# Second experts scatter by marks; the last stage loads plainly and computes the shared expert

## The chip, the cores and the metric

The kernel runs on one core of a Trainium2 chip. The metric is the time of one execution on the device in microseconds, lower is better. All times of the trace come from one profiled execution.

## The reference

Four layers act on x of 8 x 256 tokens with 256 features, each as x = x + layer(layernorm(x)): causal attention A (32 heads of 8, 8 key heads), a mixture of experts (FFN), latent attention B (16 heads), and the same FFN with the same weights a second time. The FFN is what the change touches:

```python
h = _rmsnorm(hidden_states, norm_w)             # hidden_states is the layernormed x
scores = softmax(x @ gate_w.T)                  # 32 experts
topk_w, topk_ids = top_k(scores, 4); topk_w /= topk_w.sum()
# tokens in order of expert; expert e holds up to C = 2*N//E = 512 of them, the others are dropped
buf[sorted_eid, pos] = x[tok]
g, u = split(einsum('ech,ehf->ecf', buf, w13)); eo = einsum('eci,eih->ech', silu(g) * u, w2)
out_slots = eo[sorted_eid, pos]                 # a dropped place reads what lies at its expert's last
routed[tok] += out_slots * flat_w[order]
shared = silu(x @ shared_gate_w) * (x @ shared_up_w) @ shared_down_w
out = residual + routed + shared
```

There are 2048 tokens, so 8192 pairs of token and choice.

## The kernel before

Everything is float32 but parts of attention A. x lies in SBUF (`g.x`, 16 tiles of 128 tokens x 256) all the time. Five stages follow one another, each a block in which the five engines run their own lists and wait for each other by semaphores: `attention_a`, `ffn_experts` "f1", `attention_b`, `ffn_experts` "f2", `combine_and_store`. Within a block the order of every engine is written out by hand: attention B runs steps t from -3 to 9, with 16 units v in each, one head of one batch per unit, and `SLOTS_OF` names the side work of a unit and `BEHIND` the batch that it belongs to.

A `Router` runs beside each attention, some steps behind it. For a batch of two tiles it makes the normed rows `xin`, turns them on TensorE ("Rt", copied to `xin_t` by ScalarE), multiplies them with 288 columns of weights ("G0", "G1", lines 408 to 412: 128 of the shared gate, 32 of the router, 128 of the shared up), picks four experts per token on VectorE (`choose`, `mark`, `count`, `run_on`), finds each token's place in its expert with a product ("P", lines 417 and 418, which also turns the shared activation, line 420), computes the slot (`locate`, `slots`) and sends each row to four slots of `slots_in` in device memory: 8 indirect DMAs per batch on GpSimd (`send`, line 390). The shared expert runs here too: tanh on ScalarE (438), two products on VectorE (343, 347), the product with w_down ("D", line 425), and the addition to x (450). Then GpSimd still has the layer's roots (`layer_root`, `rms_root`), the scaling of half of the probabilities (line 1204) and the gathers of the first experts' results (`gather`, line 1197).

`Route` then counts the blocks of 128 rows that the experts use, with two tables: which expert owns a block, and where its rows lie.

`ffn_experts` runs over 96 blocks. SP loads the 128 rows of a block (line 1588) into a ring of 8 and stores the result (1592), alternately; TensorE turns them (`turn`, 1616), multiplies with w13 (`gate_up`, 1625) and w2 (`down`, 1633); ScalarE copies and takes silu; VectorE copies the expert's weights (`stage_weights`, 1676), multiplies (`activate`, 1682) and moves the result out (`move_out`, 1687). In the first 19 blocks VectorE also turns every slot into the row of `results` it will have (`relocate`, 1693 to 1698). The reload of half of w2, which attention B used as scratch, is issued by SP at the end of attention B (1189).

`combine_and_store`: GpSimd gathers 128 rows of `results` for each of 16 tiles and 4 choices (line 1740), VectorE multiplies each by its weight and adds it to x (1752), SP stores x by batches (1777).

## Time and profile before

| | |
|---|---|
| three runs | 1318.77, 1324.37, 1322.74 us; median 1322.74 |
| the profiled execution | 1318.07 us, of which the span of the trace 1316.4 |
| busy: TensorE, VectorE, ScalarE, GpSimd | 1065.1, 842.2, 672.2, 580.3 us |
| attention A | 0 to 390.8 us |
| first experts | 390.8 to 549.5 |
| attention B, with its tail from 1028 | 549.5 to 1070.4 |
| second experts | 1070.4 to 1225.3 |
| last stage, after a hand-over of 3.0 | 1228.3 to 1316.4 |

The stages were told apart by the first and last instruction of each stage's lines. Shares of the whole span say little here, because the stages have different bounds; each is to be read alone. A matmul of float32 shows as two records, a transpose as one. The durations of TensorE's records overlap, and so do VectorE's at their ends: what one takes of its engine is the distance from its start to the next start, where the engine doesn't idle.

### The profile page before, as it was taken

What the parts mean: (1) busy time and instruction counts of PE and PEld (TensorE: products, weight loads), DVE (VectorE), ACT (ScalarE), POOL (GpSimd) and SP (SyncE); (2) the same over time, 40 slices, a digit from 0 to 9 for tenths busy, and PEclk for the clock granted to TensorE, in tenths of its full rate; (3) what the DMA queues carried; (4) which work ended last, traced back from release to release, by engine and by line L of the source; (5) the groups of instructions that cost most, each with busy time, mean ns of one, the idle gap of its engine ahead of it and who ended that gap; (6) DMA issues with size and microseconds to landing.
All of it is one profiled execution on the core that took longest, in us unless ns stands there. A gap on an engine that the chain in (4) does not pass through costs nothing. (4 is left out here: it accounts for less than half of the span.)

```text
span 1316.4 us, 23840 instructions
## 1 busy us (share of the span) xinstructions
PE 1065.1 (81%) x6796; PEld 791.6 (60%) x6796; DVE 842.2 (64%) x2524; ACT 672.2 (51%) x1891; POOL 580.3 (44%) x717
## 2 busy tenths in 40 slices
PE   4588999999639999867999999999999459999200
PEld 2344555554218999734767777777777349999100
DVE  4565788876437666447687887877765358666333
ACT  2155677776414444336677767777677224444000
POOL 3123467667660000145556767677457320000576
PEclk8688999999959999879999999999999769999655
DMA  3366765551527555311001111110000235555344
GB/s 111 86 204 198 236 188 156 147 165 38 172 89 248 175 169 173 117 51 33 13 21 33 38 41 37 37 45 33 13 22 33 96 100 161 177 172 166 100 124 124
DMA packets 117838, 142.85 MB, mean 109 GB/s; under 512 B 12896, under 2 KB 106736, under 8 KB 116560
## 3 DMA queue, kind: packets, MB, share of 16 engines
q1 hardware_dynamic: 78192, 77.99, 19.8%
q0 software_dynamic: 13376, 37.50, 9.1%
q10 hardware_dynamic: 26144, 25.86, 6.1%
q8 instruction: 58, 0.95, 0.3%
q14 instruction: 68, 0.56, 0.1%
HBM read 76.02 MB, written 65.14 MB: 107 GB/s over the span
## 5 line engine op out<-in xcount | busy, mean ns | idle before, releaser
L1625 PE MATMUL f_experts_ps_g<-f_experts_rows_t,f_experts_stage 128*128 128x128 f32 x1536 | 206.3, 278 | 0.3 <-issue 0.2
L1625 PEld LDWEIGHTS f_experts_ps_g<-f_experts_rows_t,f_experts_stage 128*128 128x128 f32 x1536 | 189.7, 194 | 1.1 <-issue 0.7
L1204 POOL TENSOR_SCALAR g_w<-g_w,b_share 128x256 f32<-128x256 f32 x128 | 133.2, 1041 | 115.3 <-DVE b_share L1478 113.3
L1344 ACT ACTIVATE g_w<-b_ps_s,b_peak 128x256 f32<-128x256 f32 x256 | 119.1, 471 | 108.6 <-DVE b_peak L1485 107.5
L947 DVE TENSOR_REDUCE a_row_max<-a_ps_m 128x2 bf16<-128x512 f32 (+1 forms) x192 | 129.6, 683 | 51.3 <-PE a_ps_m L719 50.3
L848 ACT ACTIVATE a_probs<-a_ps_s 128x512 f32<-128x512 f32 x192 | 113.7, 603 | 80.8 <-PE a_ps_s L687 80.4
L1197 POOL DMA_INDIRECT b_got<-results,g_slot_out x64 | 69.5, 1086 | 170.4 <-POOLq L136 157.6
L1740 POOL DMA_INDIRECT store_got<-results,g_slot_out x64 | 63.9, 999 | 179.9 <-PEq L1758 160.7
L1243 PE MATMUL b_ps_s<-b_k_t,b_weights_q_t 128*128 128x256 f32 x512 | 133.6, 383 | 0.0
L654 POOL TENSOR_SCALAR_AFFINE_SELECT a_probs<-a_probs 128x512 f32<-128x512 f32 x128 | 85.6, 676 | 106.3 <-ACT a_probs L848 105.7
L1651 ACT COPY f_experts_rows_t<-f_experts_ps_t 128x256 f32<-128x256 f32 x192 | 71.4, 372 | 105.1 <-PE f_experts_ps_t L1616 104.8
L1243 PEld LDWEIGHTS b_ps_s<-b_k_t,b_weights_q_t 128*128 128x128 f32 x512 | 93.5, 189 | 42.4 <-issue 28.8
L1485 DVE TENSOR_REDUCE b_peak<-b_ps_s 128x2 f32<-128x512 f32 x128 | 87.8, 686 | 48.7 <-PE b_ps_s L1243 48.6
L1633 PE MATMUL f_experts_ps_o<-g_w,f_experts_act_t 128*128 x384 | 115.2, 382 | 0.7 <-DVE f_experts_act_t L1682 0.7
L1682 DVE TENSOR_TENSOR f_experts_act_t<-f_experts_silu,f_experts_ps_g 128x128 f32<-128x128 f32 x192 | 55.1, 287 | 94.1 <-ACT f_experts_silu L1656 94.0
L1656 ACT ACTIVATE f_experts_silu<-f_experts_ps_g 128x128 f32<-128x128 f32 x192 | 53.2, 277 | 102.4 <-PE f_experts_ps_g L1625 102.4
L717 PE MATMUL a_ps_m<-a_k_t,g_w 72*128 72x128 bf16 (+1 forms) x512 | 79.3, 260 | 20.4 <-DMA g_w<-a_scratch 12.2
L1676 DVE COPY f_experts_stage<-g_w 128x512 f32 x192 | 80.3, 419 | 23.8 <-issue 20.4
L1616 PE MATMUL f_experts_ps_t<-g_consts,f_experts_rows 128*128 128x128 f32 x384 | 75.1, 278 | 20.7 <-DMA f_experts_rows<-slots_in 20.6
L687 PE MATMUL a_ps_s<-g_w,a_k_t 73*128 73x512 bf16 x192 | 75.4, 395 | 11.4 <-DMA g_w<-a_max_t 8.6
L390 POOL DMA_INDIRECT slots_in<-b_r_xin,b_r_slot_in x64 | 67.0, 1047 | 35.0 <-DVE b_r_slot_in L385 20.1
L1687 DVE COPY f_experts_res<-f_experts_ps_o 128x256 f32<-128x256 f32 x192 | 80.2, 418 | 1.6 <-PE f_experts_ps_o L1633 1.1
(298 smaller groups left out, 2343.4 us busy)
## 6 DMA issues: line engine op xcount, KB each, us to landing
f_experts_rows<-slots_in SPq DMA_DIRECT2D x192, 128.0 KB, 2.2
results<-f_experts_res SPq DMA_DIRECT2D x192, 128.0 KB, 1.9
slots_in<-a_zeros ACTq DMA_DIRECT2D x16, 1024.0 KB, 5.5
g_w<-a_scratch SPq DMA_DIRECT2D x48, 192.0 KB
g_w<-in_w ACTq DMA_DIRECT2D x4, 2048.0 KB, 9.4
g_w<-in_w SPq DMA_DIRECT2D x6, 1024.0 KB, 8.9
a_scratch<-a_parts_t SPq DMA_DIRECT2D x8, 512.0 KB, 3.3
a_k_t<-a_scratch SPq DMA_DIRECT2D x72, 32.0 KB
```

The costliest lines, as they stand in the source:

```text
L654: nc.gpsimd.affine_select(out=probs[:, v % PROBS], in_=probs[:, v % PROBS], compare_op=ALU.is_ge, fill=0.0, base=0, pattern=[[0, REP], [1, ...
L717: nc.tensor.matmul(bank[:, r], q_t[0:KROWS, b % 2, first + r, c * P:(c + 1) * P], k_t[0:KROWS, b % K_RING, group, 0:(c + 1) * P], start=(r ...
L848: nc.scalar.activation(probs[:, v % PROBS].rearrange("p r t -> p (r t)"), ps_s[:, v % 2], ACT.Exp, scale=float(DA) ** -0.5).then_inc(p_rea ...
L947: nc.vector.tensor_reduce(row_max[:, c, first:first + reps], ps_m[:, n % 2].rearrange("p (r s) -> p r s", s=(c + 1) * P), AX.X, ALU.max).t ...
L1204: nc.gpsimd.tensor_scalar(probs[:, n % PROBS, 0], probs[:, n % PROBS, 0], share[:, n % SMALL, 0:1], None, ALU.mult).then_inc(p_scaled, 1)
L1243: last = nc.tensor.matmul(ps_s[:, n % 2, c * T:(c + 1) * T], q_t[:, at(b, h), c], k_t[:, b % 2].rearrange("p c s -> p (c s)"), start=True, ...
L1344: last = nc.scalar.activation(probs[:, n % PROBS, c], ps_s[:, n % 2, c * T:(c + 1) * T], ACT.Exp, bias=peak[:, n % SMALL, c:c + 1], accum_ ...
L1485: nc.vector.tensor_reduce(peak[:, n % SMALL], ps_s[:, n % 2].rearrange("p (c s) -> p c s", c=2), AX.X, ALU.max, negate=True).then_inc(peak ...
L1625: last = nc.tensor.matmul(ps_g[:, j % 2, half * P:(half + 1) * P], stage[:, j % STAGES, k, half * INNER:(half + 1) * INNER], rows_t[:, j % ...
L1633: nc.tensor.matmul(ps_o[:, j % 2, 0:D], act_t[:, j % DEEP], g.w2[:, bass.ds(owner_of(j), 1), :].rearrange("p o f -> p (o f)"), start=True, ...
L1676: nc.vector.tensor_copy(stage[:, j % STAGES].rearrange("p k f -> p (k f)"), g.w13[:, bass.ds(owner, 1)].rearrange("p o k f -> p (o k f)")) ...
L1687: nc.vector.tensor_copy(res[:, j % RING], ps_o[:, j % 2, 0:D]).then_inc(res_ready, 1)
```

## The change

Attention A, the first experts and their gathers stay, but a row of `slots_in` gets 4 more columns (260 instead of 256). The memory is cleared with zeros and 65536 in the first of them, and the routes of the second experts send with a row as many marks as make their sum 4 x token + choice. The second experts add the marks up (`aim`, `aim_at`), and GpSimd scatters each result row to this place of a new tensor `chosen`; rows that hold no token have a mark beyond the bound and aren't written. The gathering last stage becomes a plain load. What a dropped choice needs (the result in its expert's last place) is kept apart: the last row of each block goes to `lasts`, VectorE works out each token's dropped weight per expert (`spread`), and the last stage adds it by a product. The shared expert leaves attention B: the turned rows go to device memory and come back during the second experts, and the last stage computes it from them.

```diff
@@ Router @@
+    def marks(self, k):
+        return 0
...
-            in_=self.xin[:, s, c], in_offset=None, bounds_check=E * CAP - 1, oob_is_err=False).then_inc(self.sent[s], 16)
+            in_=self.xin[:, s, c, 0:D + self.marks(k)], in_offset=None, bounds_check=E * CAP - 1, oob_is_err=False).then_inc(self.sent[s], 16)
@@ class DeferringRouter(Router), used by attention_b @@
+    WORK = ("Rt", "G", "P")
+    def marks(self, k):
+        return TOPK - k
...
+        self.nc.vector.tensor_scalar(xin[:, D:D + 1], self.g.const("marks"), float((b * 2 + c) * P * TOPK), None, ALU.add)
...
+        elif name == "G":
+            read(pe, ("Rt", b))
+            free(pe, (name, b))
+            for c in range(2):
+                for k in range(KD):
+                    last = nc.tensor.matmul(bank[:, c * E:(c + 1) * E], self.xin_t[:, k, c], g.w_gates[:, k, LOGIT_AT:LOGIT_AT + E],
+                                            start=(k == 0), stop=(k == KD - 1))
@@ attention_b @@
-    SLOTS_OF = {0: ("G1", "T"), ... 6: ("R2", "D"), ... 14: ("Rt", None), 15: ("G0", None)}
+    SLOTS_OF = {0: (None, "T"), ... 6: ("R2", None), ... 14: ("Rt", None), 15: ("G", None)}
...
         def _(sp):
+            sp.wait_ge(zeros_made, 1)
+            for b in range(B):
+                router.store_turned(sp, b, read)
+                if b < B // 2:
+                    read(sp, ("M4", b + 3))
+                    clear_chosen(sp, g, zeros, b * 2, cleared)
+                    clear_chosen(sp, g, zeros, b * 2 + 1, cleared)
             sp.wait_ge(weighed, B * GROUPS)
...
+            router.all_stored(sp)
+            sp.wait_ge(cleared, 16 * B)
...
-                    if v == 7 and 0 <= t - 2 < B:
-                        router.add_shared(dve, t - 2, ps_w[:, bank_of["D", t - 2]], left[bank_of["D", t - 2]])
...
-                            router.open_gate(dve)
...
-                            router.pass_up(dve)
@@ ffn_experts, with over and shared in the second experts @@
                 wait(sp, turned, j - RING + 1)
+                if over:
+                    wait(sp, marked, j - RING + 1)
...
+            def keep_last(j):
+                sp.wait_ge(res_ready, j + 1)
+                sp.dma_start(g.lasts[j:j + 1, :], res[P - 1:P, j % RING]).then_inc(kept[j % RING], 16)
...
+                if over and t == 2 * RING:
+                    shared.load(sp)
                 if t >= RING - 1:
-                    store(t - RING + 1)
+                    if over:
+                        keep_last(t - RING + 1)
+                    else:
+                        store(t - RING + 1)
...
+            def scatter(j):
+                pool.wait_ge(aimed, j + 1)
+                pool.wait_ge(res_ready, j + 1)
+                nc.gpsimd.indirect_dma_start(
+                    out=g.chosen, out_offset=bass.IndirectOffsetOnAxis(ap=target[:, j % RING], axis=0),
+                    in_=res[:, j % RING], in_offset=None, bounds_check=NTOK * TOPK - 1, oob_is_err=False).then_inc(stores[j % RING], 16)
...
+            def aim(j):
+                dve.wait_ge(loads[j % RING], 16 * (j // RING + 1))
+                wait(dve, stores[j % RING], 16 * (j // RING))
+                nc.vector.tensor_tensor(marks[:, j % RING], rows[:, j % RING, D:D + 2], rows[:, j % RING, D + 2:DW], ALU.add).then_inc(marked, 1)
+            def aim_at(j):
+                dve.wait_ge(marked, j + 1)
+                nc.vector.tensor_tensor(target[:, j % RING], marks[:, j % RING, 0:1], marks[:, j % RING, 1:2], ALU.add).then_inc(aimed, 1)
...
-                if 0 <= t < TILES + 3:
+                if over:
+                    if t >= 2:
+                        aim_at(t - 2)
+                    if 0 <= t - 1 < BLOCKS:
+                        aim(t - 1)
+                    if 0 <= t < TILES + 3:
+                        over.spread(dve, t)
+                elif 0 <= t < TILES + 3:
                     relocate(t)
@@ SharedExpert, in the last stage @@
+        for half, at in enumerate((GATE_AT, UP_AT)):
+            for k in range(KD):
+                last = self.nc.tensor.matmul(self.ps_g[:, b % 2, half * 2 * P:(half + 1) * 2 * P], self.g.w_gates[:, k, at:at + INNER],
+                                             self.xin_t[:, b, k], start=(k == 0), stop=(k == KD - 1))
...
+            self.nc.tensor.matmul(half, self.act[:, b % 2, c * P:(c + 1) * P], self.g.w_down[:], start=True, stop=False)
+            last = self.nc.tensor.matmul(half, over.share_t[:, b % 2, c * P:(c + 1) * P], over.lasts[:], start=False, stop=True)
@@ combine_and_store @@
+        def load(eng, b):
+            wait(eng, added, (b - AHEAD + 1) * 2 * TOPK)
+            eng.dma_start(got[:, b % AHEAD], g.chosen[b * T * TOPK:(b + 1) * T * TOPK].rearrange("(c p k) d -> p c k d", c=2, p=P)).then_inc(loaded[b % AHEAD], 16)
...
+            shared.multiply(dve, 0)
+            for b in range(B):
+                for k in range(TOPK):
+                    for c in range(2):
+                        combine(b, k, c)
+                if b + 1 < B:
+                    shared.multiply(dve, b + 1)
...
+                if b:
+                    shared.add(dve, b - 1)
+            shared.add(dve, B - 1)
```

`AHEAD` is 6. `over.spread` has four operations per tile: two of 128x128, a sum of 128x128 to 128x32, and one of 128x4. In the last stage TensorE goes through `over.turn` (two transposes), `shared.open` (four matmuls of 256 columns) and `shared.down` (four of 256) for each batch, ScalarE copies the turned shares and takes silu.

## Rows read from the trace of the kernel before

**Rows 1.** busy time by stretch: us, engines, PE clock, DMA share, GB/s

```profile
core 0: us, PE busy (x) PEld busy (x) DVE busy (x) ACT busy (x) POOL busy (x), PEclk, DMA share, GB/s
...
1070.40:1225.30 154.90, 151.82 (x1152) 140.61 (x1152) 102.42 (x352) 63.61 (x193) 0.00 (x0) 0.98 0.53 163
...
1228.30:1316.40 88.10, 0.00 (x0) 0.00 (x0) 31.01 (x64) 0.00 (x0) 63.90 (x64) 0.50 0.42 119
650.00:950.00 300.00, 292.14 (x1704) 223.41 (x1701) 235.18 (x740) 222.63 (x706) 199.00 (x220) 1.00 0.11 33
1105.00:1215.00 110.00, 110.00 (x855) 102.74 (x854) 68.75 (x214) 46.14 (x143) 0.00 (x0) 1.00 0.56 173
1031.00:1035.00 4.00, 0.00 (x0) 0.00 (x0) 1.63 (x5) 0.00 (x0) 2.08 (x3) 1.00 1.06 356
```

**Rows 2.** order of time: last store of the experts, first gather, two more

```profile
1225.28 0.32 SPq L1592 DMA_DIRECT2D results<-f_experts_res  x1
1228.27 1.07 POOL L1740 DMA_INDIRECT store_got<-results,g_slot_out  x1 [160.70 <-PEq L1758]
...
1237.48 1.00 POOL L1740 DMA_INDIRECT store_got<-results,g_slot_out  x1 [0.30 <-issue]
...
1238.79 0.99 POOL L1740 DMA_INDIRECT store_got<-results,g_slot_out  x1 [0.30 <-issue]
```

**Rows 3.** order of time, TensorE, in attention B

```profile
948.20 1.13 PE L425 MATMUL b_ps_w<-g_w_down,b_r_act_t 128*128 128x256 f32 x4
949.17 1.03 PE L1243 MATMUL b_ps_s<-b_k_t,b_weights_q_t 128*128 128x256 f32 x4
...
975.18 1.13 PE L412 MATMUL b_ps_w<-g_w_gates,b_r_xin_t 128*128 128x288 f32 x4
976.15 0.60 PE L1267 MATMUL b_ps_t<-g_consts,g_w 128*128 128x128 f32 x4
...
987.36 0.39 PE L420 MATMUL b_ps_w<-g_consts,b_r_act 128*128 128x128 f32 x2
987.58 0.60 PE L1267 MATMUL b_ps_t<-g_consts,g_w 128*128 128x128 f32 x4
```

**Rows 4.** order of time, VectorE, in attention B's tail

```profile
1042.78 0.88 DVE L331 SCALAR_TENSOR_TENSOR b_r_xin<-b_r_xin,b_r_rrms,g_norm_w 128x256 f32<-128x256 f32 x2 [10.08 <-POOL b_r_rrms L326]
...
1057.63 0.69 DVE L450 TENSOR_TENSOR g_x<-g_x,b_ps_w 128x512 f32<-128x512 f32 x1 [0.78 <-PE b_ps_w L425]
```

**Rows 5.** DMAs to landing: two kinds; w2's reload; the experts' row loads

```profile
out_x<-g_x SPq DMA_DIRECT2D x8, 256.0 KB, 3.0
...
slots_in<-b_r_xin,b_r_slot_in POOLq DMA_INDIRECT x64, 2.5
...
DMA to landing us min/median/max: 6.1/7.3/8.6
...
DMA to landing us min/median/max: 1.9/2.2/12.6
```

**Rows 6.** order of time, TensorE: attention B's tail, start of the second experts

```profile
1045.51 4.04 PE L412 MATMUL b_ps_w<-g_w_gates,b_r_xin_t 128*128 128x288 f32 x8 [0.68 <-ACT b_r_xin_t L434]
...
1073.68 1.91 PE L1625 MATMUL f_experts_ps_g<-f_experts_rows_t,f_experts_stage 128*128 128x128 f32 x8
...
1077.71 1.06 PE L1625 MATMUL f_experts_ps_g<-f_experts_rows_t,f_experts_stage 128*128 128x128 f32 x8
```

**Rows 7.** order of time, VectorE, in the second experts

```profile
1090.27 0.42 DVE L1676 COPY f_experts_stage<-g_w 128x512 f32 x1
...
1091.14 0.15 DVE L1698 TENSOR_TENSOR g_slot_out<-g_slot_out,f_experts_moved 128x4 uint32<-128x4 uint32 x1
...
1091.81 0.42 DVE L1676 COPY f_experts_stage<-g_w 128x512 f32 x1
...
1140.21 0.29 DVE L1682 TENSOR_TENSOR f_experts_act_t<-f_experts_silu,f_experts_ps_g 128x128 f32<-128x128 f32 x1 [0.59 <-ACT f_experts_silu L1656]
```

**Rows 8.** groups by line from 650 to 1000 us: the gathers beside attention B

```profile
L1197 POOL DMA_INDIRECT b_got<-results,g_slot_out x39 | 43.1, 1104 | 6.6 <-issue 6.5
```

324 lines of the change are left out of this document (253 added, 71 removed).

## The prediction

> **What bounds the kernel now.** I read the stages first. The kernel runs five one after the other: attention A, the first experts, attention B, the second experts, and the combining last stage. The table by stage [rows 1] shows three different limits in the three that the change touches. In attention B (650 to 950 us) TensorE is busy for 292.1 of 300 us, with VectorE at 235, ScalarE at 223 and GpSimd at 199: TensorE is the bound there, so work taken off it should be time. In the second experts TensorE is busy for all of 110 us between 1105 and 1215, VectorE for 69, ScalarE for 46, GpSimd for none, and the DMA engines for 0.56. In the last stage, 88.1 us long, TensorE and ScalarE do nothing, VectorE works 31 us, GpSimd 64, DMA 0.42.
>
> Then the order of time in the last stage [rows 2]: GpSimd starts a gather every 1.31 us, and there are 64 of them: 64 x 1.31 = 83.8 of the 88.1 us. So the stage is bound by the issuing of indirect DMAs on GpSimd, at a time when nothing else runs. The change moves this issuing under the experts and replaces it by eight plain loads.
>
> **Part 1, attention B.** Out go, for each of 8 batches: 256 of the 288 columns of the gate products, the two transposes of the shared activation, and the product with w_down. Starts to starts on TensorE [rows 3]: the w_down product holds it 0.97 us (948.20 to 949.17), each of the two gate products 0.97 (975.18 to 976.15), the transposes 0.22 (987.36 to 987.58, two records, so 0.11 a record). The new product G has 8 records of 32 columns. Below it is bounded by its columns, 32/288 of 1.93 = 0.21 us, above by 8 records at 0.11 = 0.88; I take 0.88, since the transposes' rate is that of a 128-wide weight load, and these loads stay. Saved: 0.97 + 0.22 + 1.93 - 0.88 = 2.24 us a batch. Six and a half batches pass while TensorE is the bound: 14.5 us, of which I take 14 (TensorE already idles 3% here). It could be 8 if the softmax chain takes up the room and 17 if G costs 0.21. VectorE loses two 256-wide products and a 512-wide addition of 0.69 us [rows 4], ScalarE five activations; both lie under TensorE and count for nothing. What is late next is VectorE, at 235 of 300.
>
> What this stage gains: SP, which was idle, stores the turned rows (8 x 256 KB) and clears 8 MB of the new tensor in four bursts of 2 MB. Nobody waits for SP but the end of the stage. The bursts fill the DMA engines as the reload of w2 does, at a share of 1.06 [rows 1], so each takes 6 to 7 us, and the sends and gathers that GpSimd issues meanwhile are held back; queued behind them on GpSimd is the scaling of probabilities, for which TensorE's turn waits. GpSimd has a third of its time free, so I cost this at 1 us, between 0 and 4. The reload of w2 now stands behind the last stored batch on SP, so it starts about 17 us later; it lands in 8.6 us [rows 5] and still ends before the sends do: nothing. The two 1-column additions on VectorE that make the marks: nothing.
>
> **Part 2, the tail of attention B.** The last batch's route is one chain with no other work. TensorE runs at the lower clock in it: the 8 gate records take 4.04 us [rows 6]; 8 of the new ones at twice 0.11 take 1.8, so 2.2 us come back. The transposes at that clock (0.4), the copy of the activation before the copy of the places, the second copy of gates and the addition of the shared expert bring another 1 to 2. I take 3.5 (2 to 6).
>
> **Part 3, the second experts.** One block takes 1.54 us. In the first 19 blocks VectorE is as full as TensorE: its stage copies start 1.54 us apart (1090.27 and 1091.81), with no idle between its operations [rows 7]. The old relocation (three 128-wide operations and a small one) is replaced by a spread of the same four sizes: nothing. New are two tiny additions per block that compute the target; the nearest row is the 4-wide addition at 0.15 us. In the first 19 blocks they have no cover: 0 to 0.30 a block, I take 0.15, so 19 x 0.15 = 2.9 us (0 to 5.7). Afterwards VectorE waits 0.59 us a block for ScalarE [rows 7], which covers them; if that cover went, 77 more blocks would cost up to 0.3 each.
>
> The scatter on GpSimd: the nearest rows are the gathers at a pace of 1.31 us [rows 2], and in attention B, next to a busy VectorE, 1.10 us instead of 1.00 in mean [rows 8], so 1.31 to 1.41 a block, under 1.54: hidden. The slot of results that it reads is wanted again 8 blocks later, 12 us; a scatter lands in 2.5 us [rows 5]. SP issues a 1 KB store where it issued 128 KB: its queue keeps its length, and the DMA engines get less, not more. The 2 MB load of turned rows at block 16 goes ahead of the next row loads on the same queue. At the full rate of 356 GB/s [rows 1] it is 6 us and its landing 8.6 [rows 5]; the row loads have a lead of 5 to 6 blocks, 8.5 us. In the first experts, where 4 MB of weights come at the start, a row load took up to 12.6 us instead of 2.2 [rows 5]. I cost it at 2 us, between 0 and 5.
>
> **Part 4, the hand-over.** 2.99 us lie between the last store's issue and the first gather [rows 2]. A scatter is issued (1.07) and lands (2.5), so 4.4: 1.4 more (0.5 to 2.5).
>
> **Part 5, the last stage.** VectorE: 64 products at 0.40 (two in 0.88 us, the last 0.48 long, [rows 4]), 8 additions of 512 columns at 0.62 (0.69 less the same overlap), 8 products of 256 columns at 0.35: 25.6 + 5.0 + 2.8 = 33.4 us. DMA: 8 MB in and 2 MB out at 356 GB/s are 29.5 us, hidden. TensorE: w_down's product was two matmuls of 256 columns (4 records, 0.97 us); the stage has eight such matmuls a batch (4 to open, 4 going down), so 4 x 0.97 = 3.9 us, and 0.2 of transposes: 4.1 at the upper clock, next to VectorE's 4.2: hidden, barely. The first 1 MB lands 6.1 us after issue [rows 5], the last store 3.0 after its issue. 6.1 + 33.0 + 3.4 = 42.5 us in place of 88.1: 45.6 us come back (40 to 48).
>
> **The sum.** -14 - 3.5 + 1 + 2.9 + 2 + 1.4 - 45.6 = -55.8 us. Against the span of 1316.4 that is 1260.6; the profiled execution was 1318.07, 1.7 more, and lies 4.7 below the median of the three runs (1322.74). So 1262 to 1267; I predict 1264.
>
> **Rivals.**
> A, the scatter becomes the bound of the second experts. The stage copy on VectorE takes 0.42 us, once a block [rows 7]. A scatter held back by one such copy in every block would take 1.31 + 0.42 = 1.73 us: 96 x 0.19 = 18 us more, 1282. For it: an indirect DMA took 1.10 instead of 1.00 beside a busy VectorE [rows 8]. Against it: 0.10 is a quarter of what is needed, though no row has this copy and an indirect DMA side by side. The Trainium skill, "SBUF — State Buffer", section "Who interferes with whom", says that a float32 copy on VectorE within SBUF and an instruction on GpSimd lock each other out for the whole instruction; by this rule the stage is A's, 18 us longer, and by rows 8 it isn't.
> B, the last stage is bound by TensorE at its lower clock, or by loads. After 4 us of rest the 8 records of one block took 1.91 us and, 4 us later, 1.06 [rows 6]: the upper clock came back after dense work. If it doesn't here, the 4.1 us are 8, and the stage 8 x 8 + 3 = 67 in place of 42.5: 1288; with the clock back half way, 1276. Loads at 200 GB/s instead of 356 would make 10.5 MB / 200 + 6 = 58: 1280.
> C, attention B gives half, or the bursts stall it: 1271 to 1276.
> D, slower than before: one mechanism, the scatter's pace. It would have to be 1.54 + 56/96 = 2.12 us a block or more, on GpSimd in the second experts; no row of an indirect DMA comes near. The Trainium skill, "SBUF — State Buffer", section "A bandwidth-pool intuition that's wrong", has a DMA issued by GpSimd drawn out from 0.62 to 3.1 us by a copy on VectorE; by an estimate from that page the stage would take 96 x 3.1 = 298 us, and the kernel 1410.
>
> **How the numbers follow.** Forecast (1250 to 1275): 0.63. A: 0.15. B: 0.13. C: 0.06. D: 0.03. All but D are faster by far more than the 0.5% that a measurement of this kernel can tell from no change, so faster 0.96, same 0.01, slower 0.03. Leaving out D and the far end of B, the range is 1248 (every term at its good end: 17 + 6 - 3 + 47 = 67) to 1286.
>
> **What would show it.** The table by stage: last stage near 42 us with VectorE busy throughout; attention B 14 us shorter with TensorE still the bound; the second experts within 5 us of 154.9 with TensorE at 100% after block 24. In the list of waits of the second experts, VectorE's copy of results waiting for a stored scatter would be A or D; TensorE waiting for row loads near block 17 would be the bulk load. In the last stage, VectorE waiting for TensorE at a granted clock of 0.5 would be B, waiting for loads the other half of B. The forecast is wrong if attention B doesn't shorten, or if the scatter's spacing exceeds 1.54.

## The result and the profile after

The changed kernel takes 1271.55 us, the median of four runs (1269.22 to 1273.16), next to 1320.92 for the kernel before in the same session: a ratio of 0.963, 95% interval 0.960 to 0.966. The profiled execution has a span of 1267.4 us, 49.0 less than the 1316.4 before. Attention A, which the change doesn't touch, ended 2.2 us earlier in this execution (388.6 instead of 390.8; over the profiled runs of this study it ended between 386.8 and 392.2). So the change is worth 46.8 us here.

| stage | before | after | forecast | measured |
|---|---|---|---|---|
| attention B, to its last head | 478.7 | 468.2 | -14 +1 | -10.5 |
| its tail | 42.3 | 38.5 | -3.5 | -3.8 |
| second experts, first load to last result | 154.9 | 164.1 | +4.9 | +9.2 |
| hand-over | 3.0 | 3.8 | +1.4 | +0.8 |
| last stage | 88.1 | 45.6 | -45.6 | -42.5 |
| sum | | | -55.8 | -46.8 |

The table by stage of the changed kernel answers [rows 1]. Its columns are those of [rows 1].

```profile
650.00:950.00 300.00, 289.14 (x1708) 221.37 (x1707) 235.89 (x755) 222.57 (x701) 203.82 (x228) 1.00 0.21 67
1053.90:1218.00 164.10, 156.21 (x1152) 142.94 (x1152) 120.81 (x544) 63.69 (x193) 95.92 (x95) 0.97 0.50 144
1221.80:1267.40 45.60, 37.92 (x144) 24.42 (x144) 33.66 (x80) 5.97 (x16) 0.99 (x1) 0.91 0.61 231
1100.00:1200.00 100.00, 100.00 (x776) 93.28 (x775) 74.33 (x322) 41.96 (x130) 63.85 (x65) 1.00 0.53 154
```

GpSimd's 64 us of indirect DMAs have left the last stage, and 96 us of them (95 records, the scatters) lie in the second experts. From 1100 us on they are free: TensorE is busy for 100.00 of 100 us there, and a block takes 1.54 to 1.55 us as before. The 9.2 us that the second experts became longer lie in their first 42 us: 0.5 ahead of the first down product, 3.3 in the first 14 blocks and 5.4 in the two blocks at the bulk load. The last two are the places to look at. The first of them is VectorE's list while it spreads the dropped weights (order of time, one block of after and one of before):

```profile
1064.69 0.42 DVE L1877 COPY f_experts_stage<-g_w 128x512 f32 x1
...
1065.56 0.15 DVE L1901 TENSOR_TENSOR f_experts_target<-f_experts_marks 128x1 uint32<-128x1 f32 x1
1065.63 0.15 DVE L1896 TENSOR_TENSOR f_experts_marks<-f_experts_rows 128x2 f32<-128x2 f32 x1
1065.70 0.37 DVE L1968 TENSOR_REDUCE over_share<-over_hot 128x32 f32<-128x128 f32 x1
1065.98 0.28 DVE L1972 TENSOR_TENSOR over_hot<-over_hot,over_amount 128x128 f32<-128x128 f32 x1
...
1066.46 0.42 DVE L1877 COPY f_experts_stage<-g_w 128x512 f32 x1
```

```profile
1091.21 0.28 DVE L1697 TENSOR_REDUCE f_experts_moved<-f_experts_hot 128x4 f32<-128x128 f32 x1
1091.41 0.28 DVE L1695 TENSOR_TENSOR f_experts_hot<-f_experts_hot,g_shift 128x128 f32<-128x128 f32 x1
```

From stage copy to stage copy it is 1.77 us after and 1.54 before [rows 7]. The two additions of the aim hold VectorE 0.07 us each from start to start, and the sum to 32 columns holds it 0.28 where the old sum to 4 columns held it 0.20. Together 0.22 of the 0.23. Over the first 14 blocks, with the two in which VectorE also reads its table of owners (2.6 and 2.8 us), this makes 4.1 us over blocks of 1.545, and 3.3 over the same 14 blocks before. The second place is the bulk load (TensorE and SP, order of time):

```profile
1079.22 4.80 SPq L574 DMA_DIRECT2D shared_xin_t<-xin_t  x8
1084.06 0.43 SPq L1773 DMA_DIRECT2D lasts<-f_experts_res  x1
1084.74 0.36 SPq L1764 DMA_DIRECT2D f_experts_rows<-slots_in  x1
...
1090.90 0.44 PE L1804 MATMUL f_experts_ps_t<-g_consts,f_experts_rows 128*128 128x128 f32 x2 [3.51 <-DMA f_experts_rows<-slots_in]
```

The rows issued at 1084.74 follow 2 MB on the same queue. TensorE waits 3.51 us for rows, and the two blocks there take 5.87 and 2.70 us, 5.5 more than two ordinary ones. The rest beyond the wait is mostly the clock: the granted clock was 1.00 until 1090.9, 0.69 from there to 1092.5 and 0.60 to 1095.5, and the eight records of a block's gate and up product took 1.60 and 1.58 us where they take 1.06 in the block after.

The last stage in TensorE's order of time: its start, and one batch in the steady part. The second pair of numbers in a line is partitions x elements of what streams.

```profile
1221.84 0.59 PE L2006 MATMUL store_ps_share<-g_consts,over_share 128*32 128x128 f32 x2 [4.35 <-PEq L1734]
1222.22 3.09 PE L587 MATMUL store_ps_g<-shared_xin_t,g_w_gates 128*128 128x256 f32 x8
1228.71 0.61 PE L2006 MATMUL store_ps_share<-g_consts,over_share 128*32 128x128 f32 x2 [3.40 <-DMA over_lasts<-lasts,over_at]
...
1234.63 1.89 PE L587 MATMUL store_ps_g<-shared_xin_t,g_w_gates 128*128 128x256 f32 x8
1236.37 0.59 PE L598 MATMUL store_ps_y<-g_w_down,shared_act 128*128 128x256 f32 x2
1236.89 0.69 PE L599 MATMUL store_ps_y<-over_lasts,over_share_t 32*128 32x256 f32 x2
1237.51 0.70 PE L598 MATMUL store_ps_y<-g_w_down,shared_act 128*128 128x256 f32 x2
1238.14 0.69 PE L599 MATMUL store_ps_y<-over_lasts,over_share_t 32*128 32x256 f32 x2
1238.77 0.39 PE L2006 MATMUL store_ps_share<-g_consts,over_share 128*32 128x128 f32 x2
1239.00 1.89 PE L587 MATMUL store_ps_g<-shared_xin_t,g_w_gates 128*128 128x256 f32 x8
```

TensorE rests 4.35 us in the hand-over, its first products take 3.09 us where they later take 1.89, it waits 3.40 us for the gather of the last rows, and then a batch takes 4.37 us with no idle. VectorE has 4.2 us of work a batch and waits 0.18 for the silu (ScalarE's activation). So from there on the stage is bound by TensorE, if barely.

Attention B is the last part. Order of time on TensorE, first after, then the same place before:

```profile
755.69 0.97 PE L536 MATMUL b_ps_w<-g_w_gates,b_r_xin_t 128*128 128x32 f32 x8
756.50 0.63 PE L1440 MATMUL b_ps_t<-g_consts,g_w 128*128 128x128 f32 x4
...
761.30 0.60 PE L1440 MATMUL b_ps_t<-g_consts,g_w 128*128 128x128 f32 x4
762.59 1.12 PE L1481 MATMUL b_ps_w<-b_weights_wq,b_q_low_t 96*128 96x512 f32 x2 [0.69 <-ACT b_k_t L1549]
```

```profile
765.92 0.60 PE L1267 MATMUL b_ps_t<-g_consts,g_w 128*128 128x128 f32 x4
766.57 1.12 PE L1308 MATMUL b_ps_w<-b_weights_wq,b_q_low_t 96*128 96x512 f32 x2
```

The new product G takes 0.81 us, near the 0.88 of the forecast. But in the steady part a batch went from 54.71 to 53.34 us, 1.37 less instead of 2.24: from the turning of unit 0's probabilities to the first product of the queries it is now 1.29 us where it was 0.65, and the wait is for ScalarE.

### The profile page after: what moved, and what is told of

Read it like the earlier page. It is cut to its first block and busy times, and to the rows that moved or that the text cites. A ratio compares the mean times of both kernels' runs of the same rounds, so it can differ in the third digit from the quotient of the medians.

```text
span 1267.4 us, 24602 instructions
## 1 busy us (share of the span) xinstructions
PE 1089.4 (86%) x6892; PEld 806.0 (64%) x6892; DVE 854.0 (67%) x2732; ACT 670.4 (53%) x1875; POOL 615.3 (49%) x750
## 5 line engine op out<-in xcount | busy, mean ns | idle before, releaser
L1858 POOL DMA_INDIRECT chosen<-f_experts_res,f_experts_target x96 | 97.7, 1018 | 71.5 <-issue 48.6
L1877 DVE COPY f_experts_stage<-g_w 128x512 f32 x192 | 84.5, 441 | 26.2 <-issue 19.0
L878 PE MATMUL a_ps_m<-a_k_t,g_w 72*128 72x128 bf16 (+1 forms) x512 | 79.5, 260 | 18.8 <-DMA g_w<-a_scratch 10.7
L1804 PEld LDWEIGHTS f_experts_ps_t<-g_consts,f_experts_rows 128*128 128x128 f32 x384 | 54.5, 144 | 47.5 <-DMA f_experts_rows<-slots_in 28.8
L878 PEld LDWEIGHTS a_ps_m<-a_k_t,g_w 72*128 72x128 bf16 x512 | 44.3, 102 | 59.4 <-DVE a_row_max L1108 20.7
```

What stands on the lines that cost most here:

```text
L878: nc.tensor.matmul(bank[:, r], q_t[0:KROWS, b % 2, first + r, c * P:(c + 1) * P], k_t[0:KROWS, b % K_RING, group, 0:(c + 1) * P], start=(r ...
L1804: last = nc.tensor.transpose(ps_t[:, j % 2, k * P:(k + 1) * P], rows[:, j % RING, k * P:(k + 1) * P], ident)
L1858: nc.gpsimd.indirect_dma_start(out=g.chosen, out_offset=bass.IndirectOffsetOnAxis(ap=target[:, j % RING], axis=0), in_=res[:, j % RING], i ...
```

## The experiments

Eleven kernels were run. All but one are the changed kernel with the edit shown. "The excess" is the time from the first to the last down product of the second experts less 95 x 1.545 us: 0.3 before, 9.0 after. "The period" is the time from one batch to the next in the steady part of attention B.

**How the bulk load stalls.** Is it the eight issues on SP (4.80 us) or the transfer ahead of the rows? One kernel loads with one DMA, one spreads the eight DMAs over the blocks.

```diff
-        for b in range(B):
-            eng.dma_start(self.xin_t[:, b].rearrange("p k t -> p (k t)"), self.g.xin_t[b]).then_inc(self.loaded, 16)
+        eng.dma_start(self.xin_t[:].rearrange("p b k t -> p b (k t)"), self.g.xin_t.rearrange("b p f -> p b f")).then_inc(self.loaded, 16)
```

> The eight loads of turned rows (256 KB each) at block 16 of the second experts become one load of the same 2 MB, from the same queue at the same place; everything else is the changed kernel. In its trace SP issues the eight for 4.80 us and the next row load goes out only then, and blocks 14 to 16 take 11.3 us instead of 3 x 1.55, so 6.7 us too much. Theory S, the time of issuing on SP is the cause: with one issue of under 1 us at most 2 of the 6.7 stay, and the second experts take 4 to 6 us less. Theory T, the 2 MB stand ahead of the row loads in the queue: 5 to 7 us stay, and the time moves by under 1.5 us.

Measured: 1273.5 us, ratio 0.965 (0.962 to 0.968), span 1269.0. SP issues the load in 0.44 us and the next rows 1.4 us later, but the excess is 8.2, and TensorE still waits for the rows:

```profile
1081.31 0.44 SPq L573 DMA_DIRECT2D shared_xin_t<-xin_t  x1
...
1082.71 0.35 SPq L1763 DMA_DIRECT2D f_experts_rows<-slots_in  x1
...
1092.05 0.44 PE L1803 MATMUL f_experts_ps_t<-g_consts,f_experts_rows 128*128 128x128 f32 x2 [2.57 <-DMA f_experts_rows<-slots_in]
```

The issues are not the cause: the excess lies within the 6.1 to 10.1 that kernels with this part unchanged showed.

```diff
-                if over and t == 2 * RING:
-                    shared.load(sp)
+                if over and 2 * RING <= t < 2 * RING + 4 * B and t % 4 == 0:
+                    shared.load(sp, [(t - 2 * RING) // 4])
```

> The eight loads of turned rows are issued one by one, after the row loads of blocks 16, 20, ... 44. Both theories S and T expect the stall of 6.7 us to fall under 1 us and the kernel to take 6 to 7 us less than the changed one (about 1265 against 1271.5). Rival: the stall belongs to something else at block 16 (the scatters' ring, the second lap of the mark buffers); then it stays near block 16 and the time moves by under 1.5 us.

Measured: 1266.52 us, ratio 0.961 (0.957 to 0.964), span 1263.6. The same bytes in the same stage, 256 KB every fourth block: no wait for rows, the blocks there take 2.98, 1.77 and 1.64 us, and the excess is 4.1. The 2 MB in one piece ahead of the rows are the cause, and they cost 4.9 us here; the 6.7 that the expectation went by held 1.2 us of the block in which VectorE reads its table (2.77, and 2.98 in this run). The size varies: in the kernels that have the load and the spread unchanged, the two blocks at the load took 2.4 to 6.0 us too much. The waits for rows there (2.10 to 3.51 us) are one part of that. The other is the clock: in the three kernels that lost 2.4 to 3.0 us (last rows awaited late, products paired, peaks first, all below) the granted clock stayed at 1.00, and in the three that lost 5.5 to 6.0 (the changed kernel and two below) it fell to 0.5 for 3 to 7 us, in the wait or right behind it.

**The start of the last stage.** TensorE waits for the gathered last rows after its first batch, though it needs them only one batch later.

```diff
-                if b == 0:
+                if b == 1:
                     pe.wait_ge(over.lasts_loaded, 16)
-                else:
+                if b:
                     shared.down(pe, b - 1, over)
```

> Last stage: TensorE waits for the gathered last rows just before its first product with them (after the gate products of batch 1) instead of before the transposes of batch 1. In the changed kernel TensorE idles 3.4 us there, the gather landing 6.1 us after its issue, behind 6 MB of loads. Theory P, TensorE bounds the last stage from then on (4.36 us a batch, VectorE 4.2): the stage falls from 45.6 to 42 to 43 us. Rival V, VectorE or the loads bound it: under 1 us comes back.

Measured: 1268.68 us, ratio 0.962 (0.959 to 0.966), span 1265.3. The last stage takes 42.4 us instead of 45.6, a batch still 4.36. So 3.2 us of the stage were this wait and the lower clock that lasted beyond it: in the changed kernel the granted clock was back at 1.00 within 3 us of TensorE's start, fell to 0.5 again in the wait, and was at 1.00 for good 9.6 us after the start; here it rose once, 5.5 us after the start, and stayed.

**What bounds the steady part.** A matmul of the dropped weights streams 32 partitions, the others 128. The edit puts equal heights together:

```diff
+        halves = [self.ps_y[:, b % 2, c * D:(c + 1) * D] for c in range(2)]
         for c in range(2):
-            half = self.ps_y[:, b % 2, c * D:(c + 1) * D]
-            self.nc.tensor.matmul(half, self.act[:, b % 2, c * P:(c + 1) * P], self.g.w_down[:], start=True, stop=False)
-            last = self.nc.tensor.matmul(half, over.share_t[:, b % 2, c * P:(c + 1) * P], over.lasts[:], start=False, stop=True)
+            self.nc.tensor.matmul(halves[c], self.act[:, b % 2, c * P:(c + 1) * P], self.g.w_down[:], start=(c == 0), stop=False)
+        for c in range(2):
+            last = self.nc.tensor.matmul(halves[c], over.share_t[:, b % 2, c * P:(c + 1) * P], over.lasts[:], start=False, stop=(c == 1))
```

> Last stage: the four matmuls of a batch's second half are ordered w_down, w_down, last rows, last rows, instead of alternating. In the changed kernel each pair of records costs 0.62 to 0.63 us from start to start where it follows one of another height (128 rows against 32), and 0.43 where it doesn't; three such changes lie in a batch. Theory C, the change of height costs 0.2 us: two of them go, a batch takes 3.9 to 4.0 us on TensorE instead of 4.36, the stage 2 to 3 us less, until VectorE with 4.15 a batch becomes the bound: about 1.5 us less. Rival K, a matmul of 32 rows is itself slower: a batch stays at 4.36 and nothing moves.

Measured: 1266.67 us, ratio 0.961 (0.958 to 0.965), span 1262.3. TensorE's order of time in the steady part:

```profile
1242.76 1.89 PE L587 MATMUL store_ps_g<-shared_xin_t,g_w_gates 128*128 128x256 f32 x8
1244.48 1.03 PE L598 MATMUL store_ps_y<-g_w_down,shared_act 128*128 128x256 f32 x4
1245.44 1.13 PE L600 MATMUL store_ps_y<-over_lasts,over_share_t 32*128 32x256 f32 x4
1246.50 0.39 PE L2007 MATMUL store_ps_share<-g_consts,over_share 128*32 128x128 f32 x2
1246.73 1.89 PE L587 MATMUL store_ps_g<-shared_xin_t,g_w_gates 128*128 128x256 f32 x8
```

The four down products take 2.02 us from 1244.48 to 1246.50, where they took 2.40 (1236.37 to 1238.77): 0.38 for two changes of height less, 0.19 each. (The edit also turns round the order of the two halves of the result. That this isn't what costs is seen at the gate products, of which two in a row add into the same place at 0.43 a pair.) A batch is 3.97 us for TensorE now. Yet the stage got only 0.2 us shorter (45.4), for VectorE is the bound at 4.09 us a batch without idle, and its late start, by the wait of the run above, stayed. The rest of the shorter span is the smaller stall at the bulk load (excess 6.1) and an attention A that ended 1.5 us earlier, and not this edit.

**What took attention B's gain.** First the clearing bursts: this kernel leaves them out, so places that no kept choice writes are not zeroed.

```diff
-                if b < B // 2:
-                    read(sp, ("M4", b + 3))
-                    clear_chosen(sp, g, zeros, b * 2, cleared)
-                    clear_chosen(sp, g, zeros, b * 2 + 1, cleared)
...
-            sp.wait_ge(cleared, 16 * B)
```

> The changed kernel with one edit: the new tensor is not cleared during attention B (8 MB of stores less; what is left out is the zeroing of places that no kept choice writes). Attention B's batch period was 54.70 us before and 53.34 after, 1.37 less where the forecast had 2.24. Theory L (the missing part went into a chain of latencies: TensorE now waits for ScalarE's copy of the turned keys): the period stays at 53.3 to 53.4 us, attention B ends at the same time, and the whole stays within 1 us of the changed kernel. Theory K (the clearing bursts hold the sends and gathers back): the four batches with a burst get shorter, period 52.5 to 53.0, attention B 2 to 3 us shorter, span about 1265.

Measured: 1272.31 us, ratio 0.962 (0.960 to 0.965), span 1273.1, of which attention A took 391.7. The batches take 53.33 us with and without the bursts, and the table by stage differs in the transfers alone:

```profile
650.00:950.00 300.00, 289.13 (x1711) 221.19 (x1712) 233.81 (x751) 222.58 (x700) 204.34 (x229) 1.00 0.12 38
```

8 MB of stores cost nothing in attention B. Next, work back into the place of the wait: G in unit 0, where the second gate product was.

```diff
-    SLOTS_OF = {0: (None, "T"), 1: (None, "M0"), 2: (None, None), 3: ("P", "M1"), 4: ("R0", "M2"), 5: ("R1", "M3"), 6: ("R2", None), 7: ("R3", "M4"),
-                8: (None, "M5"), 9: ("R4", "M6"), 10: ("R5", "M7"), 11: ("R6", "X"), 12: ("R7", "L0"), 13: ("L1", None), 14: ("Rt", None), 15: ("G", None)}
-    BEHIND = {"X": -2, "L0": -2, "L1": -2, "Rt": 1, "G": 1, "P": 2}
+    SLOTS_OF = {0: ("G", "T"), 1: (None, "M0"), 2: (None, None), 3: ("P", "M1"), 4: ("R0", "M2"), 5: ("R1", "M3"), 6: ("R2", None), 7: ("R3", "M4"),
+                8: (None, "M5"), 9: ("R4", "M6"), 10: ("R5", "M7"), 11: ("R6", "X"), 12: ("R7", "L0"), 13: ("L1", None), 14: ("Rt", None), 15: (None, None)}
+    BEHIND = {"X": -2, "L0": -2, "L1": -2, "Rt": 1, "G": 2, "P": 2}
```

> The changed kernel with one edit: the router's product G runs in unit 0 of the next step instead of unit 15, so that unit 0, where TensorE now waits 0.7 us for the turned keys, has work again. Theory L (latencies of the unit's chain; work that was there filled the wait): the period falls from 53.3 by about the wait, to 52.5 to 52.8, and attention B ends 3 to 5 us earlier. Rival (TensorE's period is set elsewhere in the unit ring, and the wait only moves to another unit): the period stays within 0.2 us of 53.3. In the tail the same product is in the same chain, so no difference is expected there.

Measured: 1273.92 us, ratio 0.964 (0.961 to 0.966), span 1272.7 (attention A 391.1). The period is 53.32. My theory missed: G sits in unit 0, TensorE's work there is as long as expected, and it waits 0.78 us for the same copy all the same. What TensorE does before the wait doesn't move the wait's end. So the chain doesn't start at TensorE's turning of the keys. I followed it back on VectorE and ScalarE in the changed kernel (order of time):

```profile
755.89 0.69 DVE L1659 TENSOR_REDUCE b_peak<-b_ps_s 128x2 f32<-128x512 f32 x1 [1.59 <-PE b_ps_s L1416]
756.50 0.24 DVE L1627 TENSOR_TENSOR b_keys<-b_raw,g_consts 128x64 f32<-128x64 f32 x1
...
759.18 0.70 DVE L1599 SCALAR_TENSOR_TENSOR g_x<-b_got,g_weight,g_x 128x256 f32<-128x256 f32 x1
759.80 0.68 DVE L1659 TENSOR_REDUCE b_peak<-b_ps_s 128x2 f32<-128x512 f32 x1
```

```profile
760.51 0.47 ACT L1517 ACTIVATE g_w<-b_ps_s,b_peak 128x256 f32<-128x256 f32 x1 [2.29 <-DVE b_peak L1659]
...
762.16 0.38 ACT L1549 COPY b_k_t<-b_ps_w 128x256 f32<-128x256 f32 x1
```

Between two reductions of peaks VectorE has twelve small operations of the latents, a share and the addition of a gathered row: 3.91 us, the same as before. ScalarE waits 2.29 us for the second peak, then works its list down to the copy of the keys, for which TensorE waits. Of this chain the change removed only ScalarE's tanh and copy of the gates: from the first peaks to the query product it is 6.70 us, and it was 7.16. The test shortens VectorE's part, with the addition of unit 0 behind the peaks:

```diff
-                        if v < TOPK:
+                        if 0 < v < TOPK:
                             combine((t + 2) * 2, v)
...
                         peaks(n)
+                    if v == 0 and 0 <= t + 2 < B:
+                        combine((t + 2) * 2, v)
```

> The changed kernel with one edit on VectorE in attention B: in unit 0 of each step the addition of a gathered row (0.62 us of VectorE) comes behind the peaks of that unit's head, not ahead of them. Theory V (the wait of 0.69 us that took the place of the removed gate product ends with a chain that starts on VectorE: twelve small operations of the latents between two reductions of peaks, 3.91 us from one to the next before and after, then the exponentials and copies on ScalarE): the chain gets 0.62 shorter, the wait nearly goes, the batch period falls from 53.34 to 52.6 to 52.8 and attention B ends 3 to 5 us earlier, span about 1263. Rival (another chain, through the gathers or GpSimd's scaling of probabilities, ends at the same time): the period stays within 0.15 us of 53.3.

Measured: 1265.79 us, ratio 0.959 (0.957 to 0.962), span 1263.5. The period is 52.73 to 52.75, attention B with its tail takes 503.1 us instead of 506.7 (661.6 instead of 665.3 from the end of attention A), and the product follows without a wait:

```profile
755.54 0.68 DVE L1659 TENSOR_REDUCE b_peak<-b_ps_s 128x2 f32<-128x512 f32 x1
```

```profile
757.67 0.60 PE L1440 MATMUL b_ps_t<-g_consts,g_w 128*128 128x128 f32 x4
758.34 1.12 PE L1481 MATMUL b_ps_w<-b_weights_wq,b_q_low_t 96*128 96x512 f32 x2
```

The same edit in the kernel before is the control:

> The kernel before with the same edit as e9_peak_first. There the same place has a wait of 0.21 us only, since a gate product of 0.97 us lies in the stretch. Theory V: at most this 0.2 us a batch comes back, period 54.70 to 54.5, the whole within 2 us of the kernel before. Rival (the order of the peaks helps everywhere, whatever the change removed): 0.6 us a batch as in the changed kernel, period 54.1.

Measured: 1319.45 us, ratio 0.999 (0.998 to 1.001). The period is 54.60 instead of 54.71. The order of the peaks is worth 0.6 us a batch after the change and 0.1 before it. In the kernel before, this chain was hidden behind the gate product; the change uncovered it. The changed kernel's own trace agrees. In its last such place no gathered row is left to add, the two reductions of peaks lie 3.27 us apart instead of 3.91, and TensorE doesn't wait:

```profile
915.91 0.69 DVE L1659 TENSOR_REDUCE b_peak<-b_ps_s 128x2 f32<-128x512 f32 x1 [1.59 <-PE b_ps_s L1416]
...
919.18 0.68 DVE L1659 TENSOR_REDUCE b_peak<-b_ps_s 128x2 f32<-128x512 f32 x1
```

```profile
921.98 1.12 PE L1481 MATMUL b_ps_w<-b_weights_wq,b_q_low_t 96*128 96x512 f32 x2
```

In that run of the peaks the last stage took 50.1 us instead of 45.6, with the same code: TensorE stayed at the granted clock 0.5 for its first 20 us there, then 1.00 (stretches of the last stage):

```profile
1213.40:1223.00 9.60, 6.86 (x18) 4.98 (x19) 3.67 (x9) 1.11 (x3) 0.98 (x1) 0.50 0.90 337
1223.00:1233.00 10.00, 10.00 (x23) 5.88 (x22) 3.72 (x10) 1.13 (x3) 0.00 (x0) 0.51 1.03 412
1233.00:1243.00 10.00, 10.00 (x42) 6.23 (x41) 9.40 (x23) 1.49 (x4) 0.00 (x0) 1.00 0.43 161
```

In the changed kernel's own profile the first 9.2 us had 0.69 and the next ten 0.98. So the part of the gain that lies in the last stage varied by 4.5 us, with the return of the upper clock.

**The spread of the dropped weights.** Is VectorE the bound of the 1.77 us blocks?

```diff
-                    if 0 <= t < TILES + 3:
-                        over.spread(dve, t)
+                    if t >= 0 and t % 4 == 0 and t // 4 < TILES + 2:
+                        over.spread(dve, t // 4)
```

> The changed kernel with one edit: the spread of the dropped weights runs in every fourth block of the second experts, not in each of the first 19. Blocks 4 to 13 took 1.76 to 1.77 us against 1.54 to 1.55 elsewhere. Theory V (VectorE is the bound there, its work per block is longer than TensorE's 1.54; in single blocks the rings take the extra up): all blocks return to 1.54 to 1.60 but those at the bulk load, the stage is 2.5 to 4 us shorter, span 1264 to 1265. Rival (TensorE's start of the stage at a low clock, or the scatter's ring, sets 1.77): the early blocks stay at 1.7 or more and the span within 1 us of 1267.4. The bulk load's stall varies by 2 to 3 us from run to run, so the verdict is read from the blocks' starts, not from the whole.

Measured: 1270.72 us, ratio 0.963 (0.961 to 0.964), span 1268.0. All of the first 13 blocks take 1.54 to 1.55, those with a spread step and those in which VectorE reads its table too. The excess falls by 2.9 only, to 6.1: TensorE reaches the bulk load sooner and waits longer there, 4.51 us (blocks of 1.76, 7.16 and 2.30 us). The whole doesn't show the gain: attention A took 390.8 us here, and the last stage 47.0 at a granted clock of 0.83.

**What the two halves of the change are worth.** The shared expert goes back into attention B; marks, clearing, scatter and plain loads stay. The core of the edit:

```diff
-    WORK = ("Rt", "G", "P")
...
-                router.store_turned(sp, b, read)
...
-                if over and t == 2 * RING:
-                    shared.load(sp)
...
-                    shared.open(pe, b)
...
-                shared.gate(act, b)
...
-            self.nc.tensor.matmul(half, self.act[:, b % 2, c * P:(c + 1) * P], self.g.w_down[:], start=True, stop=False)
-            last = self.nc.tensor.matmul(half, over.share_t[:, b % 2, c * P:(c + 1) * P], over.lasts[:], start=False, stop=True)
+            last = self.nc.tensor.matmul(half, over.share_t[:, b % 2, c * P:(c + 1) * P], over.lasts[:], start=True, stop=True)
```

> The changed kernel with the deferral of the shared expert undone: it is computed inside attention B again as before, no turned rows are stored or loaded, and the last stage only combines and adds the product of the dropped weights. Marks, clearing, scatter and plain loads stay. Theory N (each half has its own worth, as the stage accounts say): attention B's period is 54.7 again and its end with the tail about 14 us later; the second experts lose the bulk-load stall (about 5 us less, excess over 95 x 1.545 at 4); the last stage is bound by VectorE, 64 x 0.40 + 8 x 0.62 = 30.6 us and 5 for the first load and 3.4 for the last store, 39 to 40 instead of 45.6. Together 1267.4 + 14.3 - 5 - 6 = 1270 to 1272. Rival M (marks and clears cost attention B what deferral gave it, that is the period was 54.70 before and would be higher now): period 55 or more, span 1275 or more. Rival O (the loads bound the last stage: 8 MB at the 231 GB/s seen): last stage 43 or more.

Measured: 1274.24 us, ratio 0.964 (0.962 to 0.967), span 1273.4 (attention A 390.8). The period is 54.71 to 54.74, attention B with its tail takes 521.0 us, 14.3 more than in the changed kernel and as much as before; the excess is 3.9, and the last stage takes 38.7 us. So scatter and plain loads alone bring nearly everything. The deferral of the shared expert saves 14.3 us and gives back 6.9 in the last stage and 4.2 in the second experts, from first load to last product (5.2 in the excess; 1.0 came back ahead of the first product). With attention A taken out the spans differ by 3.8 us (1271.2 against 1267.4), of which 0.7 lies in the first experts (159.3 against 158.6), which neither kernel touches. So the deferral is worth some 3.1 us, less than the times of four runs can tell.

**All together.** Loads spaced, last rows awaited late, products paired by height, spread every fourth block, peaks first.

> The changed kernel with five edits together: the turned rows are loaded by one DMA every fourth block, the last rows are waited for just ahead of their first use, the down products go by equal height (w_down twice, lasts twice), the spread runs every fourth block, and the peaks come first in unit 0. If the costs found so far are separate they add up: the second experts' excess over 95 x 1.545 falls from 9.0 to 1 to 2 us (7 to 8 less), the last stage, then bound by VectorE at 4.09 us a batch, from 45.6 to 40 to 41 (5 less), attention B 4 less: 1267.4 - 16.5 = 1251 for the span, ratio 0.95. If the edits overlap (the late waits of the last stage only move to the loads, or the spaced loads meet the spread blocks), 1256 or more.

Measured: 1255.53 us, the median of five runs, ratio 0.951 (0.949 to 0.954), span 1253.0 with attention A at 392.2. The table by stage:

```profile
1053.80:1208.80 155.00, 151.63 (x1152) 140.77 (x1152) 122.61 (x545) 63.61 (x193) 96.54 (x95) 0.98 0.52 153
1212.40:1253.00 40.60, 34.90 (x144) 25.50 (x144) 32.98 (x80) 5.96 (x16) 0.98 (x1) 0.88 0.69 260
```

The second experts are back at the 155 us of [rows 1] (154.9), with 96 scatters beside them and an excess of -0.4. The last stage takes 40.6 us. From the end of attention A to the second experts it is 661.6. Against the changed kernel's profile that is -9.3, -5.0 and -3.7 us, and attention A +3.6: the whole of the way from 1267.4 to 1253.0. The 18.0 us are more than the five edits brought one at a time (4.9, 3.2, 0.2, 2.9 and 3.7: 14.9). Two of them had been masked when alone: the spread by the bulk load, at which TensorE then waited longer, and the pairing by VectorE's late start. This version beats both kernels.

## Why the prediction was right, and where its steps were off

The time, 1271.55 us, lies in the forecast's 1250 to 1275 and 7.5 above its 1264. It also lies in the 1271 to 1276 of rival C, but what rival C says didn't come about: attention B gave three quarters of its 14 us and not half, and the bursts stalled nothing. So the forecast was right by its mechanisms and not by accident, but its sum was 9.0 us too optimistic, of which attention A's 2.2 us hid a part.

**The last stage** was read rightly: [rows 2] had 64 gathers at 1.31 us, nothing beside them, and they were the stage. 88.1 became 45.6 where I had 42.5. The 3.1 us too little are two terms. I priced eight matmuls of 256 columns at 0.97 each pair and had 4.1 us for TensorE against VectorE's 4.2; the four down products take 2.40, not 1.94, since two of four stream 32 partitions, and a change of height costs 0.19. So TensorE was the bound at 4.37, at the upper clock; that is not rival B, which needs the lower one. The start was the other, and there rival B came true in small: the 6.1 us to the first load were in the sum, but TensorE's lower clock after the rest of 4.35 us, and the wait of 3.40 us for the gathered last rows behind 6 MB of loads, were not. The late wait alone gave 42.4. With both terms gone, in the version with all edits, the stage takes 40.6, so together they cost 5.0, and other terms of the sum were 1.9 too high: VectorE takes 4.09 us a batch and not 4.2, and adds its first row 5.0 us after the stage's start and not 6.1. (In the sum, 33.4 us of VectorE became 33.0 and the last store's 3.0 became 3.4, which leaves the 42.5 as it is.)

**Attention B** was off in two ways that partly cancel. The saving per batch was 1.37 us, not 2.24: a product of 256 columns holds TensorE 0.97 us right behind the weighing of the probabilities and 0.86 elsewhere, so 0.11 of the 0.97 priced for the w_down product passed on to its successor; 0.64 went into the wait for ScalarE, and 0.16 into a longer gap ahead of the next weighing (764.42 to 765.11, 0.69 where it was 0.53). 2.24 - 0.11 - 0.64 - 0.16 = 1.33, and G took 0.07 less than priced while the turning behind it took 0.03 more: 1.37. My text had "what is late next is VectorE, at 235 of 300", which was the right engine read the wrong way: a share over 300 us says nothing of unit 0, where VectorE has 3.9 us of work in a row. Second, the 1.37 doesn't hold throughout. Taken at G, and at the first gate product of each batch in the kernel before, and with attention A taken off, the lead is 0 at the first one (702.36 and 704.51), grows by 1.37 in each of the next four batches, then by 1.86 and 2.11, and by 1.10 up to the last head: 10.5 in all. From 921.98 on the chain of the latents doesn't hold TensorE up any more, and the saving comes near the 2.24. Seven of the eight gate products lie ahead of the last head and the eighth in the tail, so six and a half batches was about right; it was the size per batch that was off. The 1 us for stores and bursts was 0.

**The tail** came out at 3.8 of 3.5. G's 8 records at the lower clock took 1.92 us, which I had at 1.8.

**The second experts** cost 9.2 and not 4.9. The mechanism of the spread was right (VectorE full, no cover for the additions): 0.23 us a block where I had 0.15. I called four operations "the same four sizes" and priced them at nothing; the sum to 128x32 takes 0.37 where the one to 128x4 took 0.28. The bulk load was right as a mechanism too, at 5.4 us over the kernel before just beyond its range of 0 to 5. I set the rows' lead of 8.5 us against the landing of 8.6 [rows 5]; but the rows behind the load arrived 11.7 us after its first issue (1079.22 to 1090.90; 10.7 with the load in one DMA), and the lower clock after the wait was in no term. The 0.5 us ahead of the first product was in none either.

**The scatter** did as the forecast said, and rival A did not come true. Two lines of GpSimd, the first in a block where the stage copy starts with it, the second in a plain one:

```profile
1076.14 1.23 POOL L1858 DMA_INDIRECT chosen<-f_experts_res,f_experts_target  x1 [0.53 <-issue]
...
1151.42 0.97 POOL L1858 DMA_INDIRECT chosen<-f_experts_res,f_experts_target  x1 [0.57 <-issue]
```

1.23 instead of 0.97: a held-back scatter exists, it loses 0.26 us to a copy of 0.42, and with its own gap of 0.30 it would still go at 1.53. It is so throughout: the 13 scatters that started within 0.05 us behind the start of a stage copy took 1.21 to 1.25 us, and those whose copy began about 0.76 later took 0.97. This is the direction of the rule in the Trainium skill, "SBUF — State Buffer", "Who interferes with whom", by which a copy on VectorE and an instruction on GpSimd lock each other out; the size is of the order of rival A's 0.42 and far from the drawn-out 3.1 us of rival D. It costs nothing, as the blocks of 1.54 us in the run with the spread every fourth block show.

**The hand-over** took 0.8 more, not 1.4.

In the sum, too optimistic by 3.5 us in attention B, 4.3 in the second experts and 3.1 in the last stage, and too pessimistic by 1.0 for the bursts, 0.6 in the hand-over and 0.3 in the tail: 9.0 of the 55.8. Attention A gave 2.2 by chance. The low end of the whole range doesn't follow from its own terms: 67 us off 1318.07 or 1322.74 are 1251 to 1256, not 1248.

What stays open: why the granted clock falls at the bulk load in some runs and not in others (waits for rows of 2.57 and 2.65 us went either way), why the upper clock returns sooner or later in the last stage, and what the deferral is worth in the combined version, where its two costs are gone. None of these was tried.

## What to carry to other kernels

Work taken from the engine that is the bound is time only as far as no other chain ends there: follow each place of it back over the other engines, by order of time, since shares over a stage don't show a full stretch of 4 us on one that is busy 78% of the time. A bulk load for later belongs in small pieces between the loads that somebody waits for; in the combined version it then cost nothing (excess -0.4). When a part of a change seems to pay, run it alone: here one half brought almost all, and the other was worth some 3 us, of the 14.3 that its own stage gained.

## What the runs showed of the hardware

- A change from matmuls that stream 128 partitions to ones that stream 32, or back, costs TensorE 0.19 us in fp32 (2.40 against 2.02 us for the same four products). The Trainium skill, "TensorE: Matmul & The Clock Gate", "Why this matters for your kernels", has a single matmul over 32 rows as long as one over 128. The pair of 32-partition products took 1.06 us and that of 128 took 0.96, so the trace roughly agrees on the matmul and adds the change. The 0.19 is the mean of the two changes taken out; the first change of a batch, ahead of the first product with the last rows, took only 0.09 (0.52 us where a pair of 128-partition records takes 0.43).
- An indirect gather of 32 rows landed 6.1 us after its issue, issued 0.8 us behind the start of six loads of 1 MB; the sends of [rows 5] land in 2.5.
- One DMA of 2 MB issues in 0.44 us, eight of 256 KB in 4.80, yet the excess behind them (8.2 and 9.0 us) is the same within what the same code varies (6.1 to 10.1).
- After the rest of 4.35 us the granted clock was back at 1.00 some 5.5 us after TensorE's start where it had no second wait (eight products in 3.62, then 2.53 us, then 1.89, in the run with the late wait). Where it waited another 2.7 to 3.5 us for the last rows, it was at 1.00 for good 9.5 to 19 us after the start; in the changed kernel and four others it had risen before, and fell again in or behind that wait.
- At the bulk load a wait of 2.10 to 2.65 us for rows left the granted clock at 1.00 in three kernels, and it fell to 0.5 in five others that waited 2.57 to 4.51 us. It made the second block 2.3 to 3.0 us long where it was 1.55 without the fall.
